# Three staging buffers, a comparison moved to ScalarE, and scores and transpositions in fewer bursts

**Profiler page.** One profiled execution on the slowest core, in us unless ns is written; L12 is line 12 of the kernel. 1 busy time (PEld: TensorE's weight loads), 2 busy tenths in 40 slices (PEclk: granted clock), 3 DMA queues, 4 the chain that ended last, 5 costly groups with the idle time before them and its releaser, 6 DMA issues.

```text
span 3653.9 us, 86515 instructions; the slowest of 8 cores (3613.2 to 3653.9 us)
## 1 busy us (share of the span) xinstructions
PE 3487.7 (95%) x32450; PEld 1946.0 (53%) x32450; DVE 2667.0 (73%) x3507; ACT 1604.1 (44%) x2090; POOL 1160.8 (32%) x1634
## 2 busy tenths in 40 slices
PE   6999999989989999999999999999999999999996
PEld 5777777667767644444444444444444444444442
DVE  3344347778777777788878887888788878887873
ACT  3666664444444443344334433443344344434431
POOL 1111112333333223343334333433343333333433
PEclk9999999999999999999999999999999999999998
DMA  9766665666665678878677877787777778777777
GB/s 195 197 192 214 222 180 164 187 184 197 215 177 163 216 165 176 180 184 189 173 181 183 191 170 181 184 187 173 182 182 185 175 180 183 187 175 182 184 167 172
DMA packets 504152, 673.80 MB, mean 184 GB/s; under 512 B 364288, under 2 KB 364416, under 8 KB 501888
## 3 DMA queue, kind: packets, MB, share of 16 engines
q0 software_dynamic: 108720, 366.04, 38.7%
q1 hardware_dynamic: 395024, 302.24, 33.5%
HBM read 501.41 MB, written 89.13 MB: 162 GB/s over the span
## 4 chain that ended last, share of the span: by engine, by line
PE 78%; DMA 7%; DVE 6%; DVEq 4%; issue 3%; ACT 1%; SPq 1%; POOL 0%; ACTq 0%; POOLq 0%
PE pp L697 40%; PE pp L720 20%; PE pp L559 10%; PE pp L645 5%; DMA stage<-wgT 2%; DVE q L1044 2%; DMA x_ln<-x 1%; DVEq L1035 1%; DMA stage<-wdT 1%; DVEq L1043 1%; DMA wgu<-wgu_scr 1%; PE pp L606 1%; DVE ln L953 1%; DVEq L955 1%; PE pp L541 1%
## 5 line engine op out<-in xcount | busy, mean ns | idle before, releaser
L697 PE MATMUL pp<-wgu,xk 128*128 128x512 fp8e4 x4096 | 951.6, 380 | 5.5 <-DMA wgu<-wgu_scr 4.7
L491 POOL DMA_DIRECT2D ring<-wdn_scr x896 | 490.1, 547 | 1369.4 <-PE pp L720 1225.8
L720 PE MATMUL pp<-ring,dA 128*128 128x512 fp8e4 x3584 | 869.2, 382 | 26.1 <-DMA dA<-mh 15.2
L559 PE MATMUL pp<-xn_fm,wqkv_sb 128*64 128x256 bf16 x6144 | 753.7, 279 | 11.1 <-issue 6.9
L561 PE MATMUL pp<-xn_fm,wqkv_sb 128*64 128x256 bf16 x6144 | 754.2, 279 | 3.8 <-issue 3.8
L697 PE MATMUL pp<-wgu,xS 128*128 128x512 fp8e4 x3072 | 716.6, 380 | 6.9 <-DVE T L1120 6.7
L559 PEld LDWEIGHTS pp<-xn_fm,wqkv_sb 128*64 128x64 bf16 x6144 | 658.9, 112 | 66.3 <-issue 41.9
L697 PEld LDWEIGHTS pp<-wgu,xk 128*128 128x128 f16 x4096 | 400.9, 98 | 492.8 <-issue 14.3
L561 PEld LDWEIGHTS pp<-xn_fm,wqkv_sb 128*64 128x64 bf16 x6144 | 658.8, 112 | 3.7 <-issue 3.5
L720 PEld LDWEIGHTS pp<-ring,dA 128*128 128x128 f16 x3584 | 351.4, 98 | 458.4 <-issue 42.5
L697 PEld LDWEIGHTS pp<-wgu,xS 128*128 128x128 f16 x3072 | 299.9, 98 | 372.4 <-issue 19.4
(11 more groups left out here) (106 smaller groups left out, 3318.3 us busy)
## 6 DMA issues: line engine op xcount, KB each, us to landing
ring<-wdn_scr POOLq DMA_DIRECT2D x896, 256.0 KB, 4.3
x_ln<-x SPq DMA_DIRECT2D x64, 512.0 KB, 7.1
stage<-wuT POOLq DMA_DIRECT2D x64, 512.0 KB, 4.8
stage<-wgT POOLq DMA_DIRECT2D x64, 512.0 KB, 5.3
x_res<-x SPq DMA_DIRECT2D x64, 512.0 KB, 10.3
stage<-wdT POOLq DMA_DIRECT2D x64, 512.0 KB, 4.8
xnew_scr<-x_res SPq DMA_DIRECT2D x64, 512.0 KB, 6.6
xnb<-xnew_scr SPq DMA_DIRECT2D x64, 512.0 KB, 4.5
```

Of the source, the lines that this page charges most:

```text
L491: g.dma_start(out=ring[w % 6][:], in_=wdn_h[DN_OPERAND[h // 4], :, 4 * (h % 4):4 * (h % 4) + 4, :].rearrange("p m f -> p (m f)")).then_inc ...
L559: t.matmul(bank[0:64, hh * 256:(hh + 1) * 256], w, xf[:, m * 512:m * 512 + 256], start=(m == 0), stop=(m == 7))
L697: ins = t.matmul(bank[:, h * 512:(h + 1) * 512], row[:, m * 128:(m + 1) * 128], w[:, m * 512:(m + 1) * 512], start=(m == 0 and i in (0, 1, ...
L720: ins = t.matmul(P[4 + i % 2][:], rows[i][:, m * 128:(m + 1) * 128], ring[w % 6][:, (m % 4) * 512:(m % 4 + 1) * 512], start=(m == 0 and i ...
```

**Timings so far.**

| | us |
|---|---|
| median of 3 runs | 3638.33 (3631.28 to 3645.02) |
| the profiled execution's own time | 3655.73 |
| its span on the slowest core (core 2) | 3653.9 |
| spans of the 8 cores | 3613.2 to 3653.9 |
| TensorE busy | 3487.7 (95%) |
| VectorE busy | 2667.0 (73%) |
| ScalarE busy | 1604.1 (44%) |
| GpSimd busy | 1160.8 (32%) |

**Computes.**

```python
def attn(x, Wqkv, Wproj, bproj):           # attention over the 16 heads of one token
    qkv = einsum('bnm,fm->bnf', x, Wqkv).reshape(b, n, 16, 192)
    q, k, v = split(qkv, 3, axis=-1)
    p = softmax(einsum('bnhd,bngd->bnhg', q, k) / 8.0)
    out = einsum('bnhg,bngd->bnhd', p, v).reshape(b, n, -1)
    return einsum('bni,mi->bnm', out, Wproj) + bproj

def weight_quant(w):                       # ternary weights
    scale = 1.0 / clip(mean(abs(w)), 1e-5)
    return clip(round(w * scale), -1.0, 1.0) / scale

def act_quant(x):                          # rows to 8 bits
    scale = 127.0 / clip(max(abs(x), axis=-1), 1e-5)
    return clip(round(x * scale), -128.0, 127.0) / scale

bitlinear = lambda x, w: einsum('bsi,oi->bso', act_quant(x), weight_quant(w))
x = x + attn(layernorm(x), Wqkv, Wproj, bproj)           # x (32, 2048, 1024) f32
y = layernorm(x)
x = x + bitlinear(silu(bitlinear(y, w_gate)) * bitlinear(y, w_up), w_down)   # 1024 -> 4096 -> 1024
```

**Patch.** The quantization's lower comparison leaves VectorE: ScalarE writes sign(w + threshold) as fp8, and VectorE's one remaining operation is min(w > threshold, sign). The two lie in slots of their own (SIGN_SLOTS, QUANT_SLOTS). There are three staging buffers in place of two, and two small buffers for the signs. The room comes from x_ln, which now overlaps xn_tm, so x_ln 0 and 1 are loaded at the end of an iteration, after the transpositions. The scores go in four bursts (slots 16, 18, 20, 22) in place of eight, the transpositions in four groups of eight matmuls, and in slots 21 and 22 ScalarE copies the transposed rows before it takes the exponentials. Left out below are the declarations of semaphores, the removal of nthr, a drain added ahead of the normalized rows, and an xS buffer that moves.

```diff
@@ -28,10 +28,10 @@
 AVEV_SLOT = {5: (0, 0), 7: (1, 0), 10: (0, 1), 12: (1, 1)}
 PROJ_SLOT = {8: (0, 0), 10: (0, 1), 13: (1, 0), 15: (1, 1)}
 PEV_SLOT = {9: (0, 0), 11: (0, 1), 14: (1, 0), 16: (1, 1)}
-XNT_SLOT = {17: (0,), 18: (1,), 19: (2,), 20: (3,), 21: (4, 5), 22: (6, 7)}
+XNT_SLOT = {18: (0, 1), 20: (2, 3), 21: (4, 5), 22: (6, 7)}
 STAT_SLOT = {5: 0, 7: 1, 8: 2, 9: 3}
 APPLY_SLOT = {11: 0, 13: 1, 14: 2, 15: 3}
-SCORE_SLOT = {16: (0, 0), 17: (0, 1), 18: (0, 2), 19: (0, 3), 20: (1, 0), 21: (1, 1), 22: (1, 2), 23: (1, 3)}
+SCORE_SLOT = {16: (0, 0), 18: (0, 1), 20: (1, 0), 22: (1, 1)}
 SUM_SLOTS = (0, 1, 3, 4, 6, 7, 9, 10, 12, 13, 15, 16, 18, 19, 21, 22)
 
 
@@ -41,7 +41,8 @@
 DN_OPERAND = (0, 1, 3, 5, 4, 6, 2)
 DN_FILL = ((0, 0, 0, 0, 0, 0, 0), (0, 6, 4, 6, 4, 6, 6), (0, 0, 0, 8, 8, 8, 8), (7, 7, 7, 7, 7, 7, 6))
 
-QUANT_SLOTS = (1, 4, 6, 8, 10, 12, 13, 15, 16, 18, 19)
+QUANT_SLOTS = (1, 4, 6, 8, 10, 12, 13, 15, 16, 18, 23)
+SIGN_SLOTS = (0, 3, 5, 7, 9, 11, 12, 14, 15, 17, 22)
 
 
 def _consts():
...
@@ -160,12 +160,13 @@
         xn_fm = [at(f"xn_fm{i}", [128, 4096], BF16, 96 * KB + 8 * KB * i) for i in range(2)]
         x_res = [at(f"x_res{s}", [128, D], F32, 128 * KB + 4 * KB * s) for s in range(NSUB)]
         xn_tm = [at(f"xn_tm{s}", [128, D], BF16, 144 * KB + 2 * KB * s) for s in range(NSUB)]
-        x_ln = [at(f"x_ln{s}", [128, D], F32, 152 * KB + 4 * KB * s) for s in range(NSUB)]
+        x_ln = [at(f"x_ln{s}", [128, D], F32, 146 * KB + 4 * KB * s) for s in range(NSUB)]
         v_sb = at("v_sb", [128, 4096], BF16, 168 * KB)
         sm = [at(f"sm{i}", [128, 512], F32, 176 * KB + 2 * KB * i) for i in range(2)]
         pT = [at(f"pT{i}", [128, 512], BF16, (180 * KB, 181 * KB, 182 * KB, 217 * KB + 768)[i]) for i in range(4)]
         q_sb = at("q_sb", [128, 4096], BF16, 183 * KB)
-        stage = [at(f"stage{i}", [128, D], F32, 191 * KB + 4 * KB * i) for i in range(2)]
+        stage = [at(f"stage{i}", [128, D], F32, (191, 195, 162)[i] * KB) for i in range(3)]
+        above = [at(f"above{i}", [128, D], FP8, (166 + i) * KB) for i in range(2)]
         q8 = [at(f"q8_{i}", [128, D], FP8, 199 * KB + KB * i) for i in range(8)]
         c_ones = at("c_ones", [128, 128], F32, 206 * KB)
         tq = at("tq", [128, 4 * D], FP8, 207 * KB)
@@ -178,9 +179,8 @@
         smx = at("smx", [128, 128], F32, 215 * KB + 896)
         lns = at("lns", [128, 64], F32, 216 * KB + 384)
         p_sb = at("p_sb", [128, 512], BF16, 216 * KB + 768)
-        neg8 = at("neg8", [128, D], FP8, 216 * KB + 768)
-
-        COFF = (151, 0, 16, 32, 82, 68, 54, 100)
+
+        COFF = (148, 0, 16, 32, 82, 68, 54, 100)
         wgu = [at(f"wgu{c}", [128, 7 * 2048], FP8, COFF[c] * KB) for c in range(8)]
         ROFF = (46, 48, 50, 52, 142, 209)
         ring = [at(f"ring{i}", [128, 2048], FP8, ROFF[i] * KB) for i in range(6)]
...
@@ -220,6 +220,8 @@
                 r = t * TOK + s * 128
                 if t >= 1:
                     sync.wait_ge(SM["v_xn"], 4 * (t - 1) + s + 1)
+                if t >= 1 and s < 2:
+                    sync.wait_ge(SM["t_xnT"], 8 * (t - 1) + 6 + 2 * s)
                 sync.dma_start(out=x_ln[s][:], in_=x_h[r:r + 128, :]).then_inc(SM[f"s_xl{s}"], 16)
 
             def load_res(t, s):
@@ -338,12 +340,15 @@
                     if it >= 1 and c in (12, 17):
                         for s in ((0, 1) if c == 12 else (2, 3)):
                             store_new(it - 1, s)
-                    if it + 2 < nt and c in (14, 15):
-                        for s in ((0, 1) if c == 14 else (2, 3)):
+                    if it + 2 < nt and c == 15:
+                        for s in (2, 3):
                             load_ln(it + 2, s)
-                    if 1 <= it < nt and c in (18, 22):
+                    if 1 <= it < nt and c in (18, 20):
                         for s in ((0, 1) if c == 18 else (2, 3)):
                             load_res(it, s)
+                    if it + 2 < nt and c == 22:
+                        for s in (0, 1):
+                            load_ln(it + 2, s)
 
             sync.wait_ge(SM["t_pj"], 4 * nt)
             for c in (5, 6, 7):
@@ -374,7 +379,7 @@
         def gpsimd_body(g):
             def stage_load(n):
 
-                g.dma_start(out=stage[n % 2][:], in_=quant_src(n % NQ)).then_inc(SM[f"s_stg{n % 2}"], 16)
+                g.dma_start(out=stage[n % 3][:], in_=quant_src(n % NQ)).then_inc(SM[f"s_stg{n % 3}"], 16)
 
             def quant_store(p):
                 i, r = p // 6, p % 6
@@ -389,8 +394,8 @@
                 if r == 5:
                     g.dma_start(out=wdn_h[1:3, :, i, :].rearrange("o p f -> p o f"),
                                 in_=src[:].rearrange("p (o f) -> p o f", o=2)).then_inc(SM[f"s_qo{p % 8}"], 16)
-                if p + 2 < NQ:
-                    stage_load(NQ + p + 2)
+                if p + 3 < NQ:
+                    stage_load(NQ + p + 3)
                 if i >= 1:
                     down_sum(i - 1, r)
                 if p == NQ - 1:
...
@@ -562,10 +568,9 @@
                                        start=(m == 0), stop=(m == 7))
                 ins.then_inc(SM["t_qkv"], 1)
 
-            def scores(it, pr, part):
-
-                q = part // 2
-                if part == 0:
+            def scores(it, pr, q):
+
+                if q == 0:
                     if pr == 0:
                         t.wait_ge(SM["a_qkv"], 24 * it + 16)
                         if it == 0:
@@ -580,15 +585,14 @@
                         t.matmul(PS[pr][i][:].rearrange("p (n c) -> p n c", c=64), c_mask[rows, 0:128],
                                  c_mask[rows, 128:192].rearrange("p c -> p () c").broadcast_to([64, 8, 64]),
                                  start=True, stop=False)
-                for j in range(4 * (part % 2), 4 * (part % 2) + 4):
+                for j in range(8):
                     w = pr * 16 + q * 8 + j
                     for b in range(4):
                         n = w * 4 + b
                         ins = t.matmul(PS[pr][q][32 * b:32 * b + 32, j * 64:(j + 1) * 64],
                                        q_sb[:, n * 32:(n + 1) * 32], k_sb[:, n * 64:(n + 1) * 64],
                                        start=False, stop=(j == 7))
-                if part % 2 == 1:
-                    ins.then_inc(SM["t_S"], 1)
+                ins.then_inc(SM["t_S"], 1)
 
             def vT(a, g):
                 if g == 0:
@@ -823,8 +827,18 @@
                     sc.copy(dst[:, 1], P[7][:].rearrange("p (h w) -> p h w", h=16)).then_inc(SM["u_AV"], 1)
 
             def abs_sum(p):
-                sc.wait_ge(SM[f"s_stg{p % 2}"], 16 * (p // 2 + 1))
-                sc.activation(stage[p % 2][:], stage[p % 2][:], AF.Abs, accum_out=acc_sb[:, sum_column(p):sum_column(p) + 1]).then_inc(SM["a_abs"], 1)
+                sc.wait_ge(SM[f"s_stg{p % 3}"], 16 * (p // 3 + 1))
+                sc.activation(stage[p % 3][:], stage[p % 3][:], AF.Abs, accum_out=acc_sb[:, sum_column(p):sum_column(p) + 1]).then_inc(SM["a_abs"], 1)
+
+            def above_low(p):
+
+                n, w = NQ + p, quant_matrix(p)
+                if p == 0:
+                    sc.wait_ge(SM["v_scale"], 1)
+                sc.wait_ge(SM[f"s_stg{n % 3}"], 16 * (n // 3 + 1))
+                if p >= 2:
+                    sc.wait_ge(SM["v_q"], p - 1)
+                sc.activation(above[p % 2][:], stage[n % 3][:], AF.Sign, bias=thr[:, w:w + 1], saturate=False).then_inc(SM["a_above"], 1)
 
             def take_p1(n):
                 if n == 0:
@@ -884,14 +898,17 @@
                         av_ev(it - 1, *AV_SLOT[c])
                     if it >= 1 and c in (1, 2):
                         expo(it - 1, 1, c - 1)
-                    if c in (21, 22):
-                        expo(it, 0, c - 21)
                     if it + 1 < nt and c in XNT_SLOT:
                         for g in XNT_SLOT[c]:
                             xnT_ev(it + 1, g)
+                    if c in (21, 22):
+                        expo(it, 0, c - 21)
                     if n0 <= it < n1:
                         for p in slot_pieces(it, c, np1, n0, SUM_SLOTS):
                             abs_sum(p)
+                    if n1 <= it:
+                        for p in slot_pieces(it, c, np2, n1, SIGN_SLOTS):
+                            above_low(p)
                     if it == nt - 1 and c == 9:
                         x_round(0)
                     if it == nt - 1 and c == 20:
@@ -971,6 +988,7 @@
                     v.wait_ge(SM["g_rs1"], NSUB + tt)
                 if tt >= 1:
                     v.wait_ge(SM["t_xnT"], 8 * (tt - 1) + 2 * s + 2)
+                v.drain()
                 TS(xn_tm[s][:], x_ln[s][:], lns[:, L + 2 * s:L + 2 * s + 1], lns[:, L + 12 + s:L + 13 + s],
                    ALU.subtract, ALU.mult).then_inc(SM["v_xn"], 1)
 
...
@@ -1030,10 +1047,9 @@
             def quantize(p):
 
                 n, w = NQ + p, quant_matrix(p)
-                st = stage[n % 2]
```

(21 more changed lines are left out.)

**After the run.** Change in run time: -1.5%.

The kernel after takes 3584.46 us in the median, against 3638.33 us; the ratio of the times is 0.985, 95% interval 0.9822 to 0.9877, about 54 us. The kernel before takes some us more or less from one session to the next, so its times of the same session are given where no ratio is.

A forecast was written before the change was run, and what follows sets the result against it. It took TensorE, often held up, to bound the kernel while weights are quantized. Waits and clock give back 58 us; less 10 for late signs, less 5 for moved waits, plus 5 for bursts: about 48, so 3590 us, range 3562 to 3624.

The forecast's parts named there:

- Where the time would come from: Iterations 7 to 15, while weights are quantized: TensorE starts matmuls below the summing rate, about 51 us lost over nine iterations.
- the terms for waits and clock: Quantizing iterations: 35 us from transpositions' waits for copies, 9 of 13 from the residual add, 14 from the clock; 58 us.
- The change breaks the circle by order alone: Slots 21 and 22: transpositions wait for copies, copies for exponentials, those for VectorE's subtraction behind quantization; copying first returns 35 us.
- waits that move elsewhere: A charge of 5 us against the gain, for waits that turn up elsewhere after the change.
- The sign named as a side effect: Quantization: 96 comparisons of 0.841 us, about 81 us, leave VectorE, so the residual add comes sooner.
- the punctual residual add: Quantizing iterations: TensorE's wait for the residual add shrinks as VectorE is relieved; 9 of 13 us credited.
- The clock: Granted clock falls to 0.77 and 0.89 after waits, about 1.7 us lost each time; some 14 us for eight.
- 10 us for signs that meet late blocks: ScalarE, which evicts the qkv banks: a sign waiting for a late staged block stalls evictions; 10 us charged.
- 5 us for fewer bursts of scores and transpositions: TensorE in attention: fewer bursts credited with only 5 us over the kernel, without a row for a switch.

**Why the total was right and its parts were not.**

**The main cause is the comparison that left VectorE for ScalarE.** Two kernels that differ in nothing else, both with three staging buffers, the moved loads of rows, the old order and bursts, and the last block of an iteration in slot 23, have a ratio to the kernel before of 1.0015 with the comparison on VectorE and 0.9862 with the sign on ScalarE. Their quantization stretches, from the first quantized block to the first feed-forward product, are 690.9 and 648.1 us (690.2 in the kernel before, 654.9 with the full change, whose ratio is 0.985). With the sign and only two buffers the ratio was 0.9877 (0.9834 to 0.9919) and the stretch 650.8 us. Nothing tried without the sign came near: the order of copies and exponentials alone 1.0027, the fewer bursts alone 1.0013, both 1.001, the last block in slot 23 alone 3631.43 us, and three buffers alone 3621.92 us, where the kernel before took 3633.14 and 3638.56. The sign needs its place too: with two buffers and the last block back in slot 19 the ratio was 0.9958 and the stretch 675.8 us.

**Where the time would come from: right.** The prediction put the loss in the iterations that quantize and estimated it by TensorE's rate of matmuls there. 35.3 of the 55.5 us between the cores' mean spans are from that stretch. The rate gave about 51 us lost, of which the terms for waits and clock gave back 58, more than there was by the same count; both were read on a core near the upper end, where TensorE waited 35.3 us for the copies of transposed rows, against a mean of 28.4 over the eight. Another 15.8 us, ahead of the first quantized block, were not in the sum at all, though a row for them had been read: the absolute sums waited 32.3 us for blocks, and wait 5.9 after. What shortened those iterations stays open. Three kernels with three buffers and the old order and bursts do exactly the same there, and they end at 531.0, 537.5 and 540.5 us; those with two buffers end between 536.8 and 543.7. The full change, 526.3 us, is 4.7 us below the lowest of them, and the three that do the same there are 9.5 us apart, so one trace of each does not settle it.

**"The change breaks the circle by order alone": wrong, and this was the largest term.** The prediction credited 35 us, TensorE's wait for the copies of transposed rows, to taking those copies before the exponentials, and set only 5 us against it for waits that move elsewhere. With the order alone that wait went, the wait for the residual add rose from 15.1 to 32.3 us (560 to 1180 us), a wait of the first qkv matmuls for copies, 10.9 us, was new, and the kernel was 0.27% slower (1.0012 to 1.0042): 28 of the 35 us moved. It was the sign that removed this wait: with it, two buffers and the old order, the wait was 0.5 us. The row named the place where TensorE met a late VectorE, not why VectorE was late. Moving the last block behind the subtractions was another way round the same place; it cut the exponential's wait for VectorE from 49.3 to 1.4 us and the residual add's rose to 34.5. Four kernels that removed no work from VectorE and added no buffer, one of them the kernel before, all needed 690 to 696 us, and a fifth 688.2. That fits a VectorE whose list sets the pace, whatever TensorE is seen to wait for, but VectorE's waiting for blocks can't be what counts by itself: with the last block late that fell from 74.9 to 28.3 us and, with three buffers, 11.0, and nothing was gained. Which of VectorE's operations has to come sooner was not shown.

**The sign named as a side effect: mis-sized.** The prediction had it at about 81 us off VectorE, which is right (75 us in the busy times), but let it earn 9 us, the punctual residual add. It earned 39.4 us of the stretch with two buffers, slot 23 included, and 42.8 us in the pair that differs in nothing else. The punctual add did not come with the full change: TensorE waited 17.9 us for it, against 15.1 before. The sum had no term for the third buffer, which was only said to cover part of VectorE's waits for blocks; it is worth 19.2 us of the stretch without the sign, the moved loads of rows included, and 2.7 on top of it. VectorE was 79% busy there (555.38 of 704.00 us), and that looked like room; yet in the chain of waits its operations, its queue and the loads of its blocks have at least 45% of the time (the eight such entries of the first row below, 11.1 to 2.1%). For 560 to 1180 us, the kernel before, then the sign alone:

```profile
by line: DVE q L1044 11.1%; PE pp L559 10.9%; DMA stage<-wgT 10.0%; PE pp L645 8.9%; issue 7.2%; DVEq L1035 5.9%; DMA stage<-wdT 5.4%; DVEq L1043 4.5%; DVE ln L953 3.4%; DVEq L955 3.0%; DMA wgu_scr<-tq 2.2%; DVEq L1000 2.1%; DVE neg L1036 1
```

```profile
by line: PE pp L564 33.8%; PE pp L650 14.7%; issue 7.4%; DVE q L1061 6.4%; PE pp L546 2.9%; DVEq L1060 2.5%; PE pp L566 2.0%; PE pp L592 2.0%; DMA wgu_scr<-tq 1.7%; DMA stage<-wuT 1.7%; DVEq L1019 1.6%; ACT above L842 1.6%; DMA stage<-wdT 1
```

Before, the quantizing operation heads the chain and TensorE's first qkv line has 10.9% of it; with the sign that line has 33.8%. The chain moved from VectorE to TensorE.

**The clock: right in kind, too small.** The sum had 14 us for the granted clock behind the waits. In windows of the whole stretch, on the slowest core of each, it was 0.96 before and 0.99 after, about 28 and 7 us of full speed lost, so 21 us came back, as much as the idle time itself (20.8 us). Around one wait of the kernel before, a gap of 2.73 us that ended at 931.36 us, windows of 2 us show it (busy time of TensorE, its weight loads, VectorE, ScalarE and GpSimd, with instructions; then granted clock, DMA share and GB/s):

```profile
930.00:932.00 2.00, 0.54 (x7) 0.42 (x8) 1.90 (x4) 1.89 (x4) 1.98 (x4) 1.00 0.83 246
932.00:934.00 2.00, 2.00 (x26) 1.71 (x25) 1.81 (x3) 1.68 (x4) 0.96 (x1) 0.67 0.91 287
934.00:936.00 2.00, 2.00 (x36) 1.32 (x32) 1.82 (x4) 0.59 (x1) 0.00 (x0) 0.50 0.51 197
936.00:938.00 2.00, 2.00 (x36) 1.80 (x33) 1.88 (x3) 0.09 (x1) 0.00 (x0) 0.97 0.04 12
```

The clock goes to half after the gap, while TensorE is already busy again, and comes back. The Trainium skill, "TensorE: Matmul & The Clock Gate", section "What's actually happening", names two levels, 1.2 and 2.4 GHz, and has the lower one follow idleness. This trace agrees: 1.00 before the fall, 0.50 in the window from 934 us, and a fall that comes behind the gap.

**10 us for signs that meet late blocks: not with this change's buffers and slots.** With three buffers and the last sign in slot 22 the 96 signs waited 0.6 us in all. The mechanism exists: with two buffers and the last sign in slot 18 they waited 80.0 us (560 to 1180 us), TensorE then waited 31.6 us for copies of v banks, and most of the gain was gone (ratio 0.9958). The length of a sign was estimated from that of an absolute value, 1.071 us; it took 1.155.

**5 us for fewer bursts of scores and transpositions: nothing.** The ratio with them alone was 1.0013 (0.9993 to 1.0034), although the score matmuls' busy time fell from 40.0 to 28.1 us.

**So the total was near by errors that offset each other**: 48 us were forecast and 54 came, with 35 us on a part that gives nothing by itself, 9 us on the part that gives most, and a clock term too small. The nearness is luck in this sense: all parts were read off the same lost time, so a part that was credited wrongly stood in for another.

**What to carry to other kernels.**

The lost rate of the engine at the bottleneck says about how much a stretch can give back (here 51 us by the rate on one core, 35 measured over eight); the wait that stands at the head of its list says only where it meets the late engine. Before crediting a reordering with that wait, ask whether the late engine gets any less to do, and where else the fast one depends on it: here the wait came back at the next such place, twice. Work moved to an engine that feeds the bottleneck needs its data early, and the slot it is given can be worth as much as the move. To price one part of a change, compare two kernels that differ in it alone, with the other parts present.

**What the runs showed of the hardware that was not expected.**

A Sign between exponentials costs no table load: the trace has one load of 1.283 us in attention, before and after the change, and one at the feed-forward part's first Silu. Before, then after:

```profile
L783 ACT ACT_TABLE_LOAD x1 | 1.3, 1283 | 21.1 <-PE pp L541 21.1
L856 ACT ACT_TABLE_LOAD x1 | 1.3, 1283 | 0.0
```

```profile
L787 ACT ACT_TABLE_LOAD x1 | 1.3, 1283 | 20.2 <-PE pp L547 20.2
L870 ACT ACT_TABLE_LOAD x1 | 1.3, 1283 | 0.0
```

The Trainium skill, "ScalarE: Activation LUTs", section "Table sets: the hidden batching unit", says that functions are loaded in named sets and that cheap ones are in every set, and names relu, copy, identity and abs; by the two rows after, Sign was in the set used for Exp here as well. The Trainium skill, "ScalarE: Activation LUTs", section "What ACT_TABLE_LOAD costs", puts an activation whose bias is a column of a tile at about 280 ns + 0.833 ns per element, which gives an estimate of 1133 ns for the sign's 1024 elements. The trace has 1155 ns in the mean.

Having the last block in slot 23 went with the larger gain of the sign, but with three buffers and both comparisons on VectorE it cost the buffer's gain: a stretch of 690.9 us in place of 671.0. In its trace TensorE waits 27.5 us for the residual add, in place of 14.5 us for the add and 7.6 for copies. Why the later place makes these adds later was not tried, nor was the sign with three buffers in the old place.
